# Routed experts of a mixture-of-experts layer: gate and up in four column tiles, the hidden block turned on VectorE, a weight ring of six

**Profiler page.** How to read it: one execution, slowest core, us unless ns; L and a number is a source line. 1 busy time by engine, 2 the same in 40 slices (tenths; PEclk the granted TensorE clock), 3 DMA queues, 4 the chain that set the end, 5 groups by cost and what they waited for, 6 DMA issues and landing times.

```text
span 324.1 us, 7366 instructions
## 1 busy us (share of the span) xinstructions
PE 288.6 (89%) x2502; PEld 194.8 (60%) x2503; DVE 127.5 (39%) x402; ACT 88.2 (27%) x224; POOL 50.4 (16%) x88
## 2 busy tenths in 40 slices
PE   4968899987989999899999899989999989999760
PEld 3735665533834885567766676757776756764450
DVE  1648868773993211332223222222323222222423
ACT  2157764442211023322221222222222212221000
POOL 1245212110077400000000000000000000001772
PEclk9999999999999999999999999999999999999895
DMA  6999999000023351268885869999948995105475
GB/s 200 351 373 372 372 370 374 24 1 2 0 82 109 113 181 36 74 253 269 318 286 169 259 194 328 383 366 378 358 152 266 344 375 189 32 0 129 129 223 166
DMA packets 55148, 69.69 MB, mean 215 GB/s; under 512 B 4030, under 2 KB 37211, under 8 KB 55131
## 3 DMA queue, kind: packets, MB, share of 16 engines
q1 hardware_dynamic: 46203, 61.60, 55.7%
q10 hardware_dynamic: 7392, 3.67, 4.6%
q0 software_dynamic: 1536, 4.20, 4.2%
HBM read 59.49 MB, written 9.96 MB: 214 GB/s over the span
## 4 chain that ended last, share of the span: by engine, by line
PE 74%; DVE 8%; issue 5%; POOL 4%; DMA 3%; ACT 3%; ACTq 1%; POOLq 0%; SPq 0%; DVEq 0%
PE bank L991 29%; PE bank L1005 13%; PE bank L914 12%; PE bank L1015 6%; PE bank L926 4%; POOL xs_flat L436 4%; PE bank L845 3%; DMA slot_rows<-late 1%; DVE h_place L504 1%; PE bank L880 1%; DVE h_place L505 1%; ACT h_place L715 1%; DMA xs_flat<-slot_rows,slot_i 1%; DMA h_place<-in_L_xattn_kernel_q_dram 1%; PE bank L863 1%
## 5 line engine op out<-in xcount | busy, mean ns | idle before, releaser
L991 PE MATMUL bank<-ring_gu,h_place 128*64 128x256 f32 x784 | 95.4, 385 | 5.0 <-issue 4.5
L991 PEld LDWEIGHTS bank<-ring_gu,h_place 128*64 128x64 f32 x784 | 53.9, 136 | 34.8 <-issue 15.1
L616 DVE COPY h_place<-xs_flat 128x128 f32 x50 | 11.4, 227 | 104.2 <-PE bank L991 100.9
L1005 PE MATMUL bank<-ring_d,h_place 128*64 128x128 f32 x784 | 51.4, 273 | 0.5 <-ACT h_place L755 0.5
L1005 PEld LDWEIGHTS bank<-ring_d,h_place 128*64 128x64 f32 x784 | 46.6, 137 | 7.2 <-ACT h_place L755 0.8
L436 POOL DMA_INDIRECT xs_flat<-slot_rows,slot_i x16 | 15.6, 978 | 191.9 <-DMA slot_rows<-late 187.4
L755 ACT COPY h_place<-bank 128x256 f32<-128x256 f32 x49 | 18.2, 372 | 83.7 <-PE bank L1015 83.7
L926 PE MATMUL bank<-shd,h_place 128*128 128x256 f32 x128 | 30.0, 395 | 2.2 <-issue 2.2
L926 PEld LDWEIGHTS bank<-shd,h_place 128*128 128x128 f32 x128 | 25.3, 199 | 7.2 <-issue 3.5
L750 ACT ACTIVATE h_place<-bank 128x256 f32<-128x256 f32 x49 | 18.8, 383 | 38.8 <-PE bank L991 38.8
L914 PE MATMUL bank<-late,shg 128*128 128x512 f32 x48 | 23.1, 603 | 4.3 <-DVE h_place L505 4.2
(11 more groups left out here) (132 smaller groups left out, 246.9 us busy)
## 6 DMA issues: line engine op xcount, KB each, us to landing
ring_gu<-L_ffn_routed_gate_w_dram SPq DMA_DIRECT2D x32, 512.0 KB, 5.9
ring_gu<-n_L_ffn_routed_up_w_dram SPq DMA_DIRECT2D x32, 512.0 KB, 7.0
ring_d<-L_ffn_routed_down_w_dram SPq DMA_DIRECT2D x32, 512.0 KB, 6.6
slot_rows<-late ACTq DMA_DIRECT2D x14, 256.0 KB, 4.4
x<-in_x_dram SPq DMA_DIRECT2D x4, 512.0 KB, 7.1
slot_rows<-zeros SPq DMA_DIRECT2D x1, 2048.0 KB, 14.4
late<-sorted_rows SPq DMA_DIRECT2D x8, 256.0 KB, 3.4
out_dram<-x SPq DMA_DIRECT2D x8, 256.0 KB
```

Source lines behind the costliest of these rows:

```text
L991: ins = te.matmul(bank[w][a * LW:(a + 1) * LW, 0:FH], x_c[:, k], ring_gu[:, s, w, k, a * FH:(a + 1) * FH], start=(k == 0), stop=(k == KD - 1))
L1005: ins = te.matmul(bank[4][a * LW:(a + 1) * LW, 0:DH], hT[:, mp, mh * LW:(mh + 1) * LW], ring_d[:, s, m, a * DH:(a + 1) * DH], start=(m == ...
```

**Timings so far.**

- median of 3 executions: 328.93 us (326.87 to 330.13)
- profiled execution, its own time: 326.08 us
- its span: 324.1 us
- busy in the span: PE 288.6, DVE 127.5, ACT 88.2, POOL 50.4 us
- routed stage, 129 to 291 us: PE busy 154.91 of 162.00 us, granted clock 1.00, DMA share 0.74, 250 GB/s
- gate and up (L991): 784 records, 95.4 us busy
- down (L1005): 784 records, 51.4 us busy
- turn (L1015): 98 records, 20.5 us busy
- copy of the turned block (L755): 49, 18.2 us busy

**Task.**

```python
x = x + xattn(layernorm(x), ctx, mask)
h = layernorm(x).reshape(2048, 256)
shared_out = (silu(h @ sg) * (h @ su)) @ sd
logits = h @ gate_w                          # 32 experts
topk_ids, scores = argmax(logits), sigmoid(max(logits))
order = argsort(topk_ids)
sorted_x = (h * scores)[order]
g = ragged_dot(sorted_x, routed_gate_w, tokens_per_expert)
u = ragged_dot(sorted_x, routed_up_w, tokens_per_expert)
d = ragged_dot(silu(g) * u, routed_down_w, tokens_per_expert)
x = x + (shared_out + d[argsort(order)])
```

**Modification.** Gate and up of a chunk are made for two halves of 32 tokens, u = 0 and 1, each in four column tiles of 32. Tile q computes, for gate and up at once, the hidden units m*128 + q*32 + f (m = 0..3, f = 0..31), so a half's gate and up lie in one PSUM bank, 128 by 256. VectorE multiplies each half and turns it with its own transpose of 32 by 32 blocks in SBUF, straight into down's stationary operand. TensorE's transposes and ScalarE's copy of the turned block are gone. ScalarE copies the result of down out of PSUM (VectorE did), GpSimd copies the tokens into `x_c` (VectorE did), one buffer for each half. The ring has six experts, walked in five rounds and a remainder of two (eight in four rounds before).

```diff
-    RING = 8
+    RING = 6
+    ROUNDS = NE // RING
+    REST = NE % RING
...
-        x_c = carve(P, KD, LW)
-        h_r = carve(P, FH)
-        hT = carve(P, KF // HALVES, P)
+        x_c = [sb(f"x_c{u}", [P, KD, LU]) for u in range(HALVES)]
+        g_silu = [carve(P, P) for u in range(HALVES)]
+        h_r = [carve(P, P) for u in range(HALVES)]
+        hT = carve(P, KF, LW)
...
+            with pool.Fori(0, n_chunks) as c:
+                col = pool.value_load(begin[0:1, bass.ds(c, 1)], min_val=0, max_val=T)
+                for u in range(HALVES):
+                    pool.wait_ge(gu_done[u], c + FREE1)
+                    g_.tensor_copy(x_c[u][:], xsT[:, :, bass.ds(col + u * LU, LU)]).then_inc(x_part[u], 1)
...
+            def gated(c, u):
+
+                dve.wait_ge(silu_done[u], c + 1)
+                dve.wait_ge(hT_ready[u], c + FREE1)
+                v.tensor_tensor(h_r[u], g_silu[u], bank[u][:, P:2 * P], ALU.mult).then_inc(h_ready[u], 1)
+
+            def turn(c, u):
+
+                dve.wait_ge(h_ready[u], c + 1 + FREE1)
+                v.transpose(hT[:, :, u * LU:(u + 1) * LU],
+                            h_r[u].rearrange("p (m f) -> p m f", m=KF)).then_inc(hT_ready[u], 1)
...
             with dve.Fori(1, n_chunks) as c:
-                take_x(c + 1)
-                gated(c)
-                take_y(c - 1)
-            take_y(n_chunks - 1)
+                gated(c, 0)
+                dve.wait_ge(down_done, c)
+                turn(c, 0)
+                gated(c, 1)
+                turn(c, 1)
...
             def silu(c):
-                act.wait_ge(g_done, HALVES * (c + 1))
-                act.wait_ge(hT_done, c)
-                a_.activation(h_r, bank[0][:, 0:FH], ACT.Silu).then_inc(silu_done, 1)
-
-            def keep_hT(c):
-                act.wait_ge(hT_done, c + 1)
-                act.wait_ge(down_done, HALVES * c)
-                a_.copy(hT.rearrange(FLAT), bank[3][:, 0:FH]).then_inc(hT_ready, 1)
+                for u in range(HALVES):
+                    act.wait_ge(gu_done[u], c + 1 + FREE1)
+                    act.wait_ge(h_ready[u], c + FREE1)
+                    a_.activation(g_silu[u], bank[u][:, 0:P], ACT.Silu).then_inc(silu_done[u], 1)
+
+            def take_y(c):
+                act.wait_ge(down_done, c + 1)
+                a_.copy(y_all[:, bass.ds(c, 1)].rearrange("p c d -> p (c d)"), bank[3][:, 0:DH]).then_inc(y_ready, 1)
...
-            def gate_up(c, s):
-
-
-                pe.wait_ge(x_ready, c + 1)
-                for w, done in ((0, g_done), (1, u_done)):
+            def gate_up(w, s):
+
+
+                columns = ring_gu[:, s].rearrange("p w k (m q f) -> p k q w m f", q=QUADS, f=LU)
+                for u in range(HALVES):
+                    pe.wait_ge(x_part[u], w)
+                    pe.wait_ge(h_ready[u], w)
                     for k in range(KD):
-                        for a in range(HALVES):
-                            ins = te.matmul(bank[w][a * LW:(a + 1) * LW, 0:FH], x_c[:, k],
-                                            ring_gu[:, s, w, k, a * FH:(a + 1) * FH],
-                                            start=(k == 0), stop=(k == KD - 1))
-                            if k == KD - 1:
-                                ins.then_inc(done, 1)
+                        for q in range(QUADS):
+                            ins = te.matmul(bank[u][q * LU:(q + 1) * LU, 0:2 * P].rearrange("p (w m f) -> p w m f", w=2, f=LU),
+                                            x_c[u][:, k], columns[:, k, q], start=(k == 0), stop=(k == KD - 1))
+                    ins.then_inc(gu_done[u], 1)
...
                 for m in range(KF):
-
-                    mh, mp = m // (KF // HALVES), m % (KF // HALVES)
                     for a in range(HALVES):
-                        ins = te.matmul(bank[4][a * LW:(a + 1) * LW, 0:DH], hT[:, mp, mh * LW:(mh + 1) * LW],
+                        ins = te.matmul(bank[3][a * LW:(a + 1) * LW, 0:DH], hT[:, m],
                                         ring_d[:, s, m, a * DH:(a + 1) * DH],
                                         start=(m == 0), stop=(m == KF - 1))
...
-            def h_transposes(c):
-
-                pe.wait_ge(h_ready, c + 1)
-                for m in range(KF // HALVES):
-                    ins = te.transpose(bank[3][:, m * P:(m + 1) * P], h_r[:, m * P:(m + 1) * P], ident[:])
-                ins.then_inc(hT_done, 1)
...
+                with pe.If(w + 1 < end):
+                    with pe.Fori(w + 1, end) as more:
+                        gate_up(more, s)
+                        down_of(more, s)
+                    pe.nop()
```

More of the change, by code:

```diff
@@ L41, in build_cross_attention_moe @@
     HALVES = 2
+    QUADS = 4
+    LU = P // QUADS
     LW = P // HALVES
@@ L45, in build_cross_attention_moe @@
     SLOTS = (MAX_CHUNKS + STORE - 1) // STORE * STORE
-    FH, DH = FF // HALVES, D // HALVES
-    RING = 8
+    DH = D // HALVES
+    RING = 6
+    ROUNDS = NE // RING
+    REST = NE % RING
     SORTED_RING = 4
@@ L51, in build_cross_attention_moe @@
     LOG_LW = LW.bit_length() - 1
-    assert D == 256 and KD == 2 and GT == 4 * P and NE % RING == 0 and FF == 512
+    assert D == 256 and KD == 2 and GT == 4 * P and REST > 0 and FF == 512
     assert SLOTS < P
@@ L183, in build_cross_attention_moe @@
         begin = sb("begin", [1, P], I32)
-        chunk_first = sb("chunk_first", [1, NE], I32)
+        turn_first = sb("turn_first", [1, NE], I32)
+        turn_end = sb("turn_end", [1, NE], I32)
         block_n = sb("block_n", [1, 1], I32)
@@ L258, in build_cross_attention_moe @@
         residual_ready = sem("residual_ready")
[L259 to L265, removed]
+        begin_ready = sem("begin_ready")
+        x_part = [sem(f"x_part{u}") for u in range(HALVES)]
+        gu_done = [sem(f"gu_done{u}") for u in range(HALVES)]
+        silu_done = [sem(f"silu_done{u}") for u in range(HALVES)]
+        h_ready = [sem(f"h_ready{u}") for u in range(HALVES)]
+        hT_ready = [sem(f"hT_ready{u}") for u in range(HALVES)]
         down_done = sem("down_done")
@@ L277, in build_cross_attention_moe @@
         FREE1 = 1
+        FREE2 = 2
         EARLY_PARTS = {t: t - 7 for t in range(7, NU + 6)}
@@ L341, in _, with refill @@
                 sp.dma_start(sorted_pair[b], sorted_t[:, 2 * u:2 * u + 2]).then_inc(sorted_in[b], 16)
-            sp.wait_ge(table_ready, 2)
-            with sp.Fori(0, NE // RING - 1) as it:
-                for s in range(RING):
[L346 to L351, removed]
+            sp.wait_ge(table_ready, 3)
+            def refill(e, s):
+                end = sp.value_load(chunk_end[0:1, bass.ds(e, 1)], min_val=1, max_val=MAX_CHUNKS)
+                for u in range(HALVES):
+                    sp.wait_ge(gu_done[u], end + FREE1)
+                load_gate_up(e + RING, s)
+                sp.wait_ge(down_done, end)
+                load_down(e + RING, s)
+            with sp.Fori(0, ROUNDS - 1) as it:
+                for s in range(RING):
+                    refill(RING * it + s, s)
+            for s in range(REST):
+                refill(RING * (ROUNDS - 1) + s, s)
             for u in range(NU):
@@ L428, in _ @@
             g_.memset(xsT[:, :, T:T + LW], 0.0).then_inc(xsT_ready, 1)
-            pool.wait_ge(table_ready, 2)
+            pool.wait_ge(table_ready, 3)
+            pool.wait_ge(begin_ready, 1)
+            pool.wait_ge(xsT_ready, NU + 1)
+            n_chunks = chunk_count(pool)
             blocks = block_count(pool)
+            with pool.Fori(0, n_chunks) as c:
[3 more added lines that the diff above has]
+                    g_.tensor_copy(x_c[u][:], xsT[:, :, bass.ds(col + u * LU, LU)]).then_inc(x_part[u], 1)
             pool.wait_ge(y_stored, HALVES * 16 * (blocks + 1))
@@ L597, in _ @@
             v.tensor_copy(chunk_end[:], chunk_cum[0:1]).then_inc(table_ready, 1)
-            v.tensor_tensor(chunk_first[:], chunk_cum[0:1], chunk_f[0:1], ALU.subtract).then_inc(table_ready, 1)
+            v.tensor_scalar(turn_end[:], chunk_cum[0:1], 1.0, None, ALU.add).then_inc(table_ready, 1)
+            v.scalar_tensor_tensor(out=turn_first[:], in0=chunk_cum[0:1], scalar=1.0, in1=chunk_f[0:1],
+                                   op0=ALU.add, op1=ALU.subtract).then_inc(table_ready, 1)
             shared_residual(0)
@@ L609, in _ @@
             dve.wait_ge(begin_done, 1)
[L610 to L627, removed]
+            v.tensor_scalar(begin[:], bank[1][0:1, 0:P], float(T), None, ALU.min).then_inc(begin_ready, 1)
+            def gated(c, u):
[6 more added lines that the diff above has]
+                            h_r[u].rearrange("p (m f) -> p m f", m=KF)).then_inc(hT_ready[u], 1)
             n_chunks = chunk_count(dve)
-            dve.wait_ge(xsT_ready, NU + 1)
-            take_x(0)
             shared_h(3 * KF)
-            take_x(1)
-            gated(0)
+            for u in range(HALVES):
+                gated(0, u)
+                turn(0, u)
```

(82 more changed lines are left out.)

**Predicted.** The prediction took TensorE to bound the routed stage: 328.9 - 12 (shorter pitch over 49 chunks) + 2.5 (stalls of added rounds) = 319.4, set at 319 us for some idle time that may go too; 8 in 10 between 308 and 332.

**After the run.** The kernel now needs 4.6% less time.

The changed kernel takes 313.4 us (median of 4, 312.42 to 314.33) against 328.81 us: 0.9536 of the time before (95% interval 0.9479 to 0.9592), 15.4 us less. The profiled execution took 313.74 us, its span is 311.9 us.

The account below looks back on a forecast made before the run.

Parts of the forecast that it names:

- TensorE is the bound: Routed stage: TensorE sets the pace, matmuls back to back, 3.19 us a chunk; VectorE, ScalarE and GpSimd off the path.
- The turn is worth 0.37 us a chunk: Between down and the next chunk's gate and up: removing TensorE's turn takes 0.37 us a chunk off TensorE.
- Four tiles of 32 stream twice what two of 64 do: Gate and up: four tiles run together, so 8192 columns take 1.6 to 2.4 us, taken as 1.8.
- a gap of 0.1 for the change of tile width: At the ends of down: going from tiles of 64 to tiles of 32 adds 0.1 us to the pitch.
- The strongest way to a slower kernel: Gate and up: fp32 passes block the queue, only two tiles run, 3.5 us, kernel near 395 us; slower given 0.20.
- Two more rounds cost 2.5 us of stalls: Ring's rounds: each costs an issue stall of 1.2 to 1.4 us; six rounds instead of four add 2.5 us.
- a pitch of 2.95 us: Routed stage, one chunk: 1.8 + 1.05 + 0.1 = 2.95 us, 0.24 less than before, 12 us over 49 chunks.
- The ring of six has less lead, but enough: Weight transfers in the routed stage: a ring of six has less lead, but the average of 250 GB/s leaves room.

**Why the prediction was right.**

The forecast was 319 us, between 308 and 332, and faster; measured were 313.4.

The main cause: TensorE sets the pace of the routed experts, and the change takes two things off its path between down and the next chunk's gate, the two transposes and the stop for VectorE's product in front of them. The pitch of a chunk fell from 3.19 to 2.89 us, 0.30 x 49 = 14.7 us of the 15.3 us by which the stage got shorter. With two unused transposes put back into the changed kernel, without a wait, it took 330.3 us against 328.0 of the kernel before, run beside it.

*TensorE is the bound.* Right. VectorE's transposes waited for it 64.1 us and GpSimd's copies 119.3 us. The matmuls of the stage waited 5.6 us in all, 3.2 of them at the ends of rounds, and none waited for weights.

*The turn is worth 0.37 us a chunk.* The size is right, the reason was half of it. The prediction took the slot as the transposes' alone. With them taken out of the kernel before and the wait left in (down then gets the product unturned, here and in the next run), it still took 324.4 us, 4 us less: the queue then stands idle for 0.2 to 0.4 us until the product is there and the loop has gone round. With the wait moved ahead of the next gate and up too, it took 298.3 us, 30 less than the kernel before, at a pitch of 2.60 us. Turn and stop had to go together, and in the change they do: down now waits for VectorE's turn of the chunk before, done 0.83 us before it is needed. The change keeps only half of these 30 us: against that run it needs 1.87 us instead of 1.73 for gate and up and 1.02 instead of 0.87 from down to the next gate, together 0.29 x 49 = 14.2 us.

*Four tiles of 32 stream twice what two of 64 do.* Right in the main. From the start of gate and up to that of down pass 1.87 us for 8192 columns, with 1.8 and a gap of 0.1 for the change of tile width forecast. That this sum fits so well is partly luck: with two tiles of 64, where no width changes, the same stretch took 1.86 us, so there was no such gap ahead of down, and the streaming took longer than 1.8. The strongest way to a slower kernel, only two tiles at work at a time and 3.5 us, did not come. Four tiles are no gain in time either: with two tiles of 64 in their place (which make half of the hidden units, in as many records as the kernel before had) the changed kernel took 306.0 us. The difference lies where down (tiles of 64) hands over to gate (tiles of 32), 1.02 us against 0.90. The Trainium skill, "TensorEngine Tiling (Array Packing)", Key Properties, says that changing the tiling mode drains the engine. Behind down the runs agree: 1.02 to 1.05 us pass where the next tiles are 32 or 128 wide, 0.87 to 0.90 where they are 64 wide too. Ahead of down the change of width shows no price (1.87 against 1.86 us), so that a drain as the cause is not shown.

*Two more rounds cost 2.5 us of stalls.* Wrong; this step made the forecast about 3 us too high, and a pitch of 2.95 us instead of 2.89 another 3. The stalls at the ends of rounds sum to 3.17 us in five places, where three took 3.86 us before. They were taken as a fixed 1.2 to 1.4 us each. But they get shorter with the work that TensorE still has queued at the loop's jump. In the kernel before, with the turn's two transposes queued behind the stop, they lasted 1.23 to 1.36 us. With the turn alone gone, and nothing queued behind the stop, they lasted 1.65 to 1.83 us; with the stop gone too, and about a microsecond of down still queued, 0.29 to 0.40 us. In the changed kernel, with down queued, they lasted 0.39 to 0.91 us; with two transposes queued behind down as well, 0.15 to 0.32 us.

*The ring of six has less lead, but enough.* Right for the weights. What it does was not seen: it keeps TensorE's unrolled loop at 288 matmuls, as many as before. With a ring of eight the changed kernel took 356.8 us, slower than before the change, with stalls of up to 10.1 us.

The loop has 384 matmuls there, and instructions were loaded in every round, 33 packets in the routed stage, with at least one in each stall over 2 us; in the changed kernel there were 6, and none in rounds two to five. For which engine they are the trace does not say. A ring of eight by itself does not do it: the kernel before has one, with 288 matmuls in the loop and no stall at a round's end over 1.36 us. Nor do 312 matmuls over a ring of six (the run with two transposes put back, without a wait). Open: that the length of the loop alone does it is not shown, for a loop of 384 matmuls over a ring of six was not tried. Open too is why gate and up in the changed form need 1.86 to 1.87 us where 1.73 to 1.77 were enough.

**What to carry to other kernels.**

In this kernel a wait in the middle of TensorE's queue cost twice: the time until it was met, and the loop's jump, which nothing queued hid (1.2 to 1.8 us at a round's end against 0.3 to 0.4). Order the queue so that work that is ready is still running when the loop jumps or a wait comes, and take away a step and the wait in front of it together. When a change lengthens an unrolled loop, look at the queue that loads instructions before blaming data.

**What the runs showed of the hardware.**

- With a longer loop of TensorE instructions were loaded in every round. At 288 matmuls a round the instruction queue loaded 0.21 MB in 13 packets over the whole execution, none of them in rounds two to five, and a round's end cost 0.39 to 0.91 us; at 384 it loaded 0.66 MB in 40 packets, 33 of them in the routed stage, and single stalls took 5.9 to 10.1 us. Away from the stalls the pitch was 2.89 us in both. The Trainium skill, "Runtime: NRT & Kernel Launch", Instruction fetch mechanics, says that code comes in blocks of 16 KiB and that a taken branch to code outside the current window of two pages stalls the engine until that is fetched. The packets, 16384 bytes each in the trace, agree with the block. The window of two does not fit the loop of 288: its first round loaded five packets, and its jumps back in the rounds behind it loaded none.
- Four column tiles with 256 different columns each nearly keep pace: 94.8 us busy for 1568 records against 95.4 us for 784 in two tiles, and 1.87 us from the start of gate and up to that of down against 1.77.
- VectorE's transpose of 128 by 128 fp32 in blocks of 32 takes 312 ns, GpSimd's copy of 128 by 64 takes 237 ns; neither was on the path.
